# Graph layer with attention: queries held as three bf16 parts in 128 rows, weighted values in a buffer of their own, slot indices copied by GpSimd

## The chip, the cores and the metric

One core of one Trainium2 chip runs the whole program in one launch. The metric is the device time of that core in microseconds (us), the median of several runs.

## The reference, cut to what matters

There are 3125 nodes of 256 features and 50000 edges, sorted by their target `dst`. After a layer norm come two attention layers of this form, and behind them a feed-forward part with eight experts, which the change doesn't touch:

```python
q, k, v = x @ Wq + bq, x @ Wk + bk, x @ Wv + bv     # (n, 4 heads, 64)
e = edge_attr @ We                                   # (50000, 4, 64), 194 inputs
kj, vj = k[src] + e, v[src] + e
logits = einsum('ehc,ehc->eh', q[dst], kj) / 8
m = segment_max(logits, dst); ex = exp(logits - m[dst])
out = segment_sum(vj * ex / segment_sum(ex, dst)[dst], dst) + x @ Ws + bs
```

## The kernel before, in words

**Node blocks** (`node_blocks`, called with kind "first" and "middle", ahead of each layer's edge pass) run over the 25 blocks of 128 nodes. TensorE turns the block (L719, L720) and multiplies it with the joined weights of k, v, q and skip (L728); VectorE adds the bias (L660) into `outs`, a ring of two. SP stores k and v as one row of `kv_table` and the skip part (L577). The queries stay in SBUF as fp32 in `k["q"]`, shape [128, 50, 256]: one entry per window of 64 nodes, held twice, in rows 0 to 63 and in rows 64 to 127. ScalarE copies the half that is in its rows already (`keep_q`, L706), SP moves the other by two DMAs (L580). In both phases SP also issues, in the blocks 8 to 12, the first group's loads for the edge pass (`first_group`). In the first phase the setup of the edge tables runs beside it: GpSimd's `pool_step` makes an index (L348) and gathers with it (L350) once a block.

**Edge pass** (`edge_pass`, once a layer). The edges are cut into 440 slots of up to 128 edges whose targets lie in one window of 64 nodes. Ten slots make a group, which is five pairs; one stage of the loop handles pair by pair the group u and finishes group u-1. There are 44 stages a layer. The work of a pair, by engine:

- SP (`load_next`, once a stage for group u+1): the slots' source indices `si` (L214, an SBUF to SBUF copy of 128x10 numbers), the local targets `drow` in two DMAs of 64 rows (L209), and ten feature tiles `ft` (L219), each after a load of the tile's number from `slots` into a register (L203). Then five stores of partial sums (L833). All of it stands in one queue in program order.
- GpSimd: two indirect DMAs (L872) fetch the rows of `kv_table` of the pair's two slots into `work`. They wait until the sums of the pair that used this part of `work` two groups earlier are done (`s_sum`).
- TensorE, in this order: `features` of the pair after next (L902, four fp32 matmuls of 112 rows by 256 columns, eight records), `queries` of the next pair (L914, L917), `sums` of an earlier pair (L929). `queries` spreads each node's query to its edges, with a one-hot matrix `hotT` as weights; slot 0 of the pair uses rows 0 to 63 and the window's entry in `k["q"]`, slot 1 rows 64 to 127 and `q_odd`. It waits for `s_prod` of the last pair, since the PSUM buffer `ps_q` isn't doubled, and for `s_odd`.
- ScalarE: `odd_queries` (L1000) copies the second slot's window into `q_odd`; `weigh` (L982) multiplies the value columns with the weights of the four heads, eight instructions a pair, from and to `work`; `evacuate` (L992) takes the sums out of PSUM.
- VectorE: `join` (L1040, gathered row plus edge part), `product` (L1051) with the queries, `logits` (L1058); once a stage two scans, the maxima, `windows` (L1090) and `turned_hot` (L1097), which makes `hotT` for the next group from `drow`.

`stages` writes the first three stages and the last two out and puts the others into a hardware loop, two stages a turn.

Of the kernel before, what the change touches and what calls it, by code (L numbers as in the profile page):

```python
# [39 lines left out]
KAT, VAT = 8, 8 + D  # L40
# [46 lines left out]
def kernel_program(nc, a):  # L87
    with ExitStack() as ctx:
# [11 lines left out]
             "chain_same": keep("chain_same", [P, T]), "chain_new": keep("chain_new", [H, 2, T]),  # L100
# [6 lines left out]
        k.update(q=flags("q", [P, 2 * NB, D]), dst_col=flags("dst_col", [P, S]),  # L107
# [66 lines left out]
class EdgeLoads:  # L174
# [6 lines left out]
    def __enter__(self):  # L181
# [6 lines left out]
        self.drow = sb("drow", [P, 2, PAIRS, P], BF16)  # L188
# [10 lines left out]

    def tile_of(self, sp, u, i, p):  # L200
        col = self.column(u, i, p)
        col = slice(col, col + 1) if isinstance(u, int) else ds(col, 1)
        return sp.value_load(self.k["slots"][0:1, 0, col], min_val=0, max_val=T - 1)  # L203

    def rows_of_nodes(self, sp, u, par):
        for i in range(2):
            lo = self.column(u, i, 0)
            rows = self.tables["local"][lo:lo + PAIRS] if isinstance(u, int) else self.tables["local"][ds(lo, PAIRS)]
            sp.dma_start(self.drow[i * WIN:(i + 1) * WIN, par], rows[None].to_broadcast([WIN, PAIRS, P])  # L209
                         ).then_inc(self.s_dr[par], 16)  # L210

    def index(self, sp, u, par):
        col = slice(u * G, (u + 1) * G) if isinstance(u, int) else ds(u * G, G)
        sp.dma_start(self.si[:, par], self.k["src_col"][:, col]).then_inc(self.s_index[par], 16)  # L214
# [15 lines left out]
def setup_and_first(nc, a, tables, k, loads):  # L230
# [4 lines left out]
    with ExitStack() as ctx:  # L235
# [3 lines left out]
        ends, ended = sb("ends", [P, T]), sb("ended", [P, 2, T])  # L239
# [9 lines left out]
        dfb, at_i, begins = sb("dfb", [P, T], I32), sb("at_i", [P, T], I32), sb("begins", [P, T])  # L249
# [103 lines left out]
        def slot_rows(v, c):  # L353
# [4 lines left out]
            c.after(nc.vector.tensor_tensor(begins[:], dfb[:], at_i[:], ALU.add))  # L358
# [4 lines left out]
            for i in range(SC):  # L363
                nc.vector.tensor_scalar(begun[:, i], begins[0:SR], slot[:, i:i + 1], 0.0, ALU.is_le, ALU.add,
# [83 lines left out]

        def tensor_start(te):
            te.wait_ge(s_pool, 8)  # L450

        def tensor_turns(te, part_no):
# [17 lines left out]
            "vector_end": vector_end, "tensor_start": tensor_start, "tensor_turns": tensor_turns})  # L470
# [36 lines left out]
def node_blocks(nc, a, tables, k, kind, loads, beside=None, s_later=None):  # L507
# [4 lines left out]
    with ExitStack() as ctx:  # L512
        sb = lambda name, shape, dt=F32: ctx.enter_context(nc.sbuf_tensor(kind + "_" + name, shape, dt))
        sem = lambda name: ctx.enter_context(nc.semaphore(kind + "_" + name))
# [19 lines left out]
        s_q, s_apassed = sem("queries"), sem("apassed")  # L534
        s_st = [sem(f"stored{i}") for i in range(2)]
# [6 lines left out]
        def queries_of(j, half, rows):  # L542

            if isinstance(j, int):
                return k["q"][rows, 2 * j + half]
# [1369 lines left out]
```

## Time and profile before

| | us |
|---|---|
| median of 3 runs (2208.1 to 2209.51) | 2209.21 |
| profiled execution, its own time | 2207.72 |
| its span from first to last instruction | 2206.0 |
| busy: PE matmul, DVE, ACT, POOL | 1932.2, 1580.0, 1343.8, 1191.2 |

The profiled execution's own time is its span and 1.7 us around it. The two edge passes take about 0.14 to 0.90 ms and 1.04 to 1.80 ms of the span. Engines are PE (TensorE), PEld (its weight loads), DVE (VectorE), ACT (ScalarE), POOL (GpSimd); SPq is the instruction queue of SP, whose DMA issues aren't counted as busy. A row of a timeline gives start, length, engine, line, operation, tiles and count; rows that follow each other are merged, so that the length of a merged row takes in what lies between.

### The profile page before, as it was taken

Reading aid. Unit: us, or ns where it says so; the run is one execution under the profiler, and the core shown is the slowest. Engines: PE = TensorE matmul, PEld = TensorE weight load, DVE = VectorE, ACT = ScalarE, POOL = GpSimd, SP = SyncE. Lnnn points to the kernel's source line nnn. Section 1 sums busy time; section 2 is a strip of 40 time slices with the busy share of each in tenths; the row PEclk is TensorE's granted clock in tenths of the full one; section 3 lists DMA queues with packets and bytes.
Section 4 is the critical chain, followed back from the end, with each engine's and each line's share of the span. In section 5 each row is a group of like instructions: output and inputs, shape, how many; then the busy total and the mean of one; then the engine's idle time right before and its main releaser. Section 6 shows DMA issues by size and latency. Waiting matters only on the chain. (4 is left out here: it accounts for less than half of the span.)

```text
span 2206.0 us, 51506 instructions
## 1 busy us (share of the span) xinstructions
PE 1932.2 (88%) x9019; PEld 1179.8 (53%) x9020; DVE 1580.0 (72%) x2649; ACT 1343.8 (61%) x4751; POOL 1191.2 (54%) x1203
## 2 busy tenths in 40 slices
PE   5889999999999999498999999999999964399896
PEld 2346655555555555244565555555555544266654
DVE  7668888888888888565888888888888866522221
ACT  1228888887888887222588888888888853121111
POOL 3255655565656556243666556566555534255554
PEclk9999999999999999699999999999999975599998
DMA  5668888888888888665888888888888858523332
GB/s 174 172 195 251 256 255 250 249 251 246 257 249 255 250 246 252 204 193 174 259 246 252 249 254 254 253 253 257 252 251 257 246 180 279 175 44 54 52 53 32
DMA packets 344313, 470.45 MB, mean 213 GB/s; under 512 B 66427, under 2 KB 278883, under 8 KB 344262
## 3 DMA queue, kind: packets, MB, share of 16 engines
q0 software_dynamic: 85440, 230.94, 38.8%
q1 hardware_dynamic: 257982, 238.12, 34.5%
q10 hardware_dynamic: 840, 0.83, 0.1%
q8 instruction: 17, 0.28, 0.1%
q14 instruction: 34, 0.28, 0.0%
HBM read 393.44 MB, written 94.25 MB: 221 GB/s over the span
## 5 line engine op out<-in xcount | busy, mean ns | idle before, releaser
L872 POOL DMA_INDIRECT e_work<-kv_table,e_si x880 | 901.5, 1024 | 600.5 <-PE e_ps_s L929 310.5
L902 PE MATMUL e_ps_e<-e_we,e_ft 112*128 112x256 f32 x3520 | 883.7, 394 | 68.0 <-DMA e_ft<-in_ft 43.4
L982 ACT ACTIVATE e_work<-e_work 128x64 f32<-128x64 f32 x3440 | 868.1, 335 | 11.3
L902 PEld LDWEIGHTS e_ps_e<-e_we,e_ft 112*128 112x128 f32 x3520 | 638.0, 191 | 289.7 <-issue 155.2
L1040 DVE TENSOR_TENSOR e_work<-e_work,e_ps_e 128x1024 f32<-128x1024 f32 x440 | 534.0, 1214 | 47.5 <-DMA e_work<-kv_table,e_si 45.7
L1051 DVE TENSOR_TENSOR e_prod<-e_work,e_ps_q 128x512 f32<-128x512 f32 x440 | 297.9, 677 | 94.7 <-issue 93.5
L914 PE MATMUL e_ps_q<-q,e_hotT 64*128 x880 | 307.2, 429 | 15.7 <-issue 13.9
L1000 ACT COPY e_q_odd<-q 64x256 f32 x440 | 176.7, 402 | 223.8 <-issue 193.2
L917 PE MATMUL e_ps_q<-e_q_odd,e_hotT 64*128 64x256 f32 x880 | 307.5, 430 | 0.0
L1058 DVE TENSOR_REDUCE e_lg<-e_prod 128x8 f32<-128x512 f32 x440 | 299.3, 680 | 3.0
L929 PE MATMUL e_ps_s<-e_work,e_seg 128*64 128x264 f32 x1760 | 296.6, 418 | 1.7 <-issue 1.7
L914 PEld LDWEIGHTS e_ps_q<-q,e_hotT 64*128 64x128 f32 x880 | 130.0, 185 | 159.9 <-issue 159.9
L992 ACT COPY e_res<-e_ps_s 128x264 f32<-128x264 f32 x440 | 161.0, 366 | 69.6 <-PE e_ps_s L929 68.8
L929 PEld LDWEIGHTS e_ps_s<-e_work,e_seg 128*64 128x64 f32 x1760 | 89.0, 136 | 148.7 <-issue 144.0
L1844 ACT ACTIVATE x_hid<-x_ps_t 128x512 f32<-128x512 f32 x56 | 33.4, 597 | 209.5 <-PE x_ps_t L1803 209.5
L1756 POOL DMA_INDIRECT out<-x_y,x_rows x56 | 89.3, 1594 | 100.5 <-DMA out<-x_y,x_rows 71.9
L1867 DVE TENSOR_TENSOR x_pre<-x_ps_h,b 128x512 f32<-128x512 f32 x56 | 38.7, 692 | 143.8 <-PE x_ps_h L1793 143.8
L917 PEld LDWEIGHTS e_ps_q<-e_q_odd,e_hotT 64*128 64x128 f32 x880 | 130.0, 185 | 0.0
L1793 PE MATMUL x_ps_h<-w,x_zT 128*128 x224 | 111.2, 619 | 14.7 <-ACT x_zT L1838 12.2
L1097 DVE TENSOR_SCALAR e_hotT<-e_drow,own_n 128x640 f32<-128x640 bf16 x88 | 49.5, 562 | 98.3 <-DMA e_drow<-local_dst 90.7
L1813 PE MATMUL x_ps_y<-w,x_hid 128*128 x448 | 105.9, 379 | 0.8 <-ACT x_hid L1844 0.8
L1813 PEld LDWEIGHTS x_ps_y<-w,x_hid 128*128 128x128 f32 x448 | 85.1, 190 | 35.9 <-issue 27.3
(268 smaller groups left out, 1452.7 us busy)
## 6 DMA issues: line engine op xcount, KB each, us to landing
e_ft<-in_ft SPq DMA_DIRECT2D x880, 112.0 KB
partials<-e_res SPq DMA_DIRECT2D x440, 132.0 KB
e_drow<-local_dst SPq DMA_DIRECT2D x176, 80.0 KB
e_work<-kv_table,e_si POOLq DMA_INDIRECT x880
kv_table<-first_outs SPq DMA_DIRECT2D x25, 256.0 KB
kv_table<-middle_outs SPq DMA_DIRECT2D x25, 256.0 KB
w<-in_w1x SPq DMA_DIRECT2D x8, 512.0 KB, 7.8
w<-in_w2x SPq DMA_DIRECT2D x8, 512.0 KB, 8.0
```

The source lines that it names most:

```text
L872: nc.gpsimd.indirect_dma_start(work[:, par, i, p, KAT:SLOT], None, tables["kv"], bass.IndirectOffsetOnAxis(si[:, par, g:g + 1], 0), bounds ...
L902: mm = nc.tensor.matmul(ps_e[:, pair_slot(par, p), i], ft[:, par, i, p, c], we[:, c], start=(c == 0), stop=(c == 1))
L914: nc.tensor.matmul(ps_q[:, 0, 0:D], hotT[half_rows(0), par, p], k["q"][half_rows(0), ds(window, 1)].rearrange("p o d -> p (o d)"), start=T ...
L917: mm = nc.tensor.matmul(ps_q[:, 1, 0:D], hotT[half_rows(1), par, p], q_odd[half_rows(1), p], start=True, stop=True)
L929: mm = nc.tensor.matmul(ps_s[i * WIN:(i + 1) * WIN, pair_slot(par, p), 0:ROW], seg[:, par, i * PAIRS + p], work[:, par, i, p, 0:ROW], star ...
L982: mul = nc.scalar.activation(row[:, h * HW:h * HW + C], row[:, VAT + h * C:VAT + (h + 1) * C], ACT.Copy, scale=row[:, h * HW + C:(h + 1) * ...
L992: nc.scalar.copy(res[:, par, p], ps_s[:, pair_slot(par, p), 0:ROW]).then_inc(s_res, 1)
L1000: nc.scalar.copy(q_odd[half_rows(1), p], k["q"][half_rows(1), ds(window, 1)].rearrange("p o d -> p (o d)")).then_inc(s_odd, 1)
L1040: nc.vector.tensor_tensor(rows, rows, ps_e[:, pair_slot(par, p), :, None, :].to_broadcast([P, 2, 2, D]), ALU.add).then_inc(s_ee, 1)
L1051: nc.vector.tensor_tensor(prod[:, pair_slot(par, p)], work[:, par, :, p, KAT:VAT], ps_q[:, :, 0:D], ALU.mult).then_inc(s_prod, 1)
L1058: nc.vector.tensor_reduce(own, prod[:, pair_slot(par, p)].rearrange("p t (h c) -> p t h c", h=H), AX.X, ALU.add).then_inc(s_lg, 1)
L1813: mm = nc.tensor.matmul(ps_y[:, s, 0:D], hid[:, s, c * P:(c + 1) * P], k["w2"][:, ds(e, 1), c].rearrange("p o d -> p (o d)"), start=(c == ...
```

## The change

`k["q"]` becomes bf16, shape [128, 50, 2, 256]. A query is cut into three bf16 parts (upper 16 bits, upper 16 bits of the rest, and what is left). Rows 0 to 63 of an entry hold the first and the last part, rows 64 to 127 the middle part and zeros. `hotT` becomes bf16 for all ten slots in all 128 rows, so that two matmuls of 128 rows a slot add up the three parts.

In `node_blocks`, `keep_q` and its two DMAs give way to: a copy of the upper bits on ScalarE (`keep_hi`), the rest on GpSimd (`remainder`), a copy of its upper bits on ScalarE (`keep_mid`), the last part on GpSimd (first) or VectorE (middle) (`lowest`), and four DMAs a block on SP, issued two blocks late:

```diff
-                for half in range(2):
-                    own, other = rows_half(half), rows_half(1 - half)
-                    sp.dma_start(queries_of(j, half, other), outs[own, s, Q0:Q0 + D]).then_inc(s_st[s], 16)
+                if later(j):
+                    store_queries(j - 2, s)
+
+            def store_queries(j, s):
+                for done in (s_hi, s_mid, s_lowest):
+                    sp.wait_ge(done, j + 1)
+                for half in range(2):
+                    own = rows_half(half)
+                    sp.dma_start(queries_of(j, half, rows_half(0), slice(0, 2)), parts[own, s, HI:LOWEST + 1]
+                                 ).then_inc(s_sq[s], 16)
+                    sp.dma_start(queries_of(j, half, rows_half(1), slice(0, 1)), parts[own, s, MID:MID + 1]
+                                 ).then_inc(s_sq[s], 16)
...
+            def split(j, s, use):
+                remainder(nc.gpsimd, j, s)
+                lowest(nc.gpsimd, j, s, use)
...
+            def step(j, s, use):
+                beside["pool_step"](pool, j, s, use)
+                if later(j, 1):
+                    split(j - 1, 1 - s, use - 1 + s)
...
                         add_x(j - 4, j % 2)
+                        remainder(nc.gpsimd, j - 4, j % 2)
...
+            eng.tensor_tensor(rest[:, s], own, upper_bits(own), ALU.subtract).then_inc(s_rest, 1)
...
+            eng.tensor_tensor(parts[:, s, LOWEST], rest[:, s], upper_bits(rest[:, s]), ALU.subtract
+                              ).then_inc(s_lowest, 1)
...
+                nc.scalar.copy(parts[:, s, HI], upper_bits(outs[:, s, Q0:Q0 + D])).then_inc(s_hi, 1)
...
+                nc.scalar.copy(parts[:, s, MID], upper_bits(rest[:, s])).then_inc(s_mid, 1)
```

ScalarE also clears the zero part of `k["q"]` once, at the start. `back` (L660) no longer waits for the query DMAs, only for those of k, v and skip, and for `s_hi` and `s_rest`. The edge pass and its loads:

```diff
-        self.drow = sb("drow", [P, 2, PAIRS, P], BF16)
+        self.drow = sb("drow", [P, 2, G, P], BF16)
...
-        for i in range(2):
-            lo = self.column(u, i, 0)
-            rows = self.tables["local"][lo:lo + PAIRS] if isinstance(u, int) else self.tables["local"][ds(lo, PAIRS)]
-            sp.dma_start(self.drow[i * WIN:(i + 1) * WIN, par], rows[None].to_broadcast([WIN, PAIRS, P])
-                         ).then_inc(self.s_dr[par], 16)
+        rows = self.tables["local"][self.columns(u)].rearrange("g e -> (g e)")
+        sp.dma_start(self.drow[:, par].rearrange("p g e -> p (g e)"), rows[None].to_broadcast([P, G * P])
+                     ).then_inc(self.s_dr[par], 16)
...
-        ps_e, ps_q = ps("ps_e", [P, 2, 2, D]), ps("ps_q", [P, 2, 512])
+        ps_e, ps_q = ps("ps_e", [P, 2, 2, D]), ps("ps_q", [P, 2, 2, D])
...
-        hotT = sb("hotT", [P, 2, PAIRS, P])
-        q_odd = sb("q_odd", [P, PAIRS, D])
-        work = sb("work", [P, 2, 2, PAIRS, SLOT])
+        hotT = sb("hotT", [P, 2, G, P], BF16)
+        work, wt = sb("work", [P, 2, 2, PAIRS, SLOT]), sb("weighed", [P, 2, 2, PAIRS, ROW])
...
             def load_next(u, par):
-                loads.index(sp, u + 1, 1 - par)
...
-                        wait_alone(pool, s_sum, u * PAIRS + (p + 1 - 2 * PAIRS), s_ppassed)
+                        wait_alone(pool, s_wv, u * PAIRS + (p + 1 - 2 * PAIRS), s_ppassed)
...
+                if not is_last(u):
+
+                    if has_c:
+                        wait_alone(pool, s_ee, u * PAIRS, s_ppassed)
+                    nc.gpsimd.tensor_copy(si[:, 1 - par], group(k["src_col"], u + 1)).then_inc(s_taken, 1)
...
-                if not isinstance(u, int) or pair >= 1:
-                    wait_alone(te, s_prod, pair, s_tpassed)
-                wait_alone(te, s_odd, pair + 1, s_tpassed)
-                nc.tensor.matmul(ps_q[:, 0, 0:D], hotT[half_rows(0), par, p],
-                                 k["q"][half_rows(0), ds(window, 1)].rearrange("p o d -> p (o d)"),
-                                 start=True, stop=True)
-                mm = nc.tensor.matmul(ps_q[:, 1, 0:D], hotT[half_rows(1), par, p],
-                                      q_odd[half_rows(1), p], start=True, stop=True)
+                if not isinstance(u, int) or pair >= 2:
+                    wait_alone(te, s_prod, pair - 1, s_tpassed)
+                for i in range(2):
+                    for c in range(2):
+                        mm = nc.tensor.matmul(ps_q[:, pair_slot(par, p), i], hotT[:, par, i * PAIRS + p],
+                                              k["q"][:, ds(windows[i], 1), c].rearrange("p o d -> p (o d)"),
+                                              start=(c == 0), stop=(c == 1))
```

`odd_queries` and its calls go. `sums` reads `wt`, and `weigh`, the exponentials and the maxima write into `wt`; `weigh` reads `work`. TensorE now loads two window numbers a pair into registers instead of one. `work` loses its 8 leading columns. A few tables of the setup (`chain_same`, `chain_new`, `ended`) become bf16 and `begins` shares `dfb`.

## Rows read from the trace of the kernel before

**Rows 1.** The timeline of SP's queue over one stage of the edge pass

```profile
502.84 0.56 SPq L214 DMA_DIRECT2D e_si<-src_col  x1
503.60 1.16 SPq L209 DMA_DIRECT2D e_drow<-local_dst  x2
505.62 10.85 SPq L219 DMA_DIRECT2D e_ft<-in_ft  x10
516.80 2.94 SPq L833 DMA_DIRECT2D partials<-e_res  x5
519.97 0.56 SPq L214 DMA_DIRECT2D e_si<-src_col  x1
```

**Rows 2.** All waits of SP's queue, 190 to 870 us, then 1095 to 1770 us

```profile
SPq L833 <- ACT e_res L992: 0.5, 1, 0.5
...
SPq L833 <- ACT e_res L992: 3.5, 1, 3.5
```

**Rows 3.** Line 214 in both passes: ns min/median/max, first and last start

```profile
L214 SPq DMA_DIRECT2D e_si<-src_col x29: 561/561/565, 330.6 to 812.9; - x29
...
L214 SPq DMA_DIRECT2D e_si<-src_col x30: 563/566/568, 1253.2 to 1748.7; - x30
```

**Rows 4.** Line 209 on SP's queue, 330 to 830 us, in the same columns

```profile
L209 SPq DMA_DIRECT2D e_drow<-local_dst x58: 477/482/488, 331.4 to 814.3; - x58
```

**Rows 5.** Stretch view: length, busy PE, PEld, DVE, ACT, POOL, clock, DMA share, GB/s

```profile
300.00:840.00 540.00, 510.12 (x2572) 311.98 (x2570) 447.04 (x658) 435.04 (x1599) 323.31 (x314) 1.00 0.86 251
```

**Rows 6.** The timeline of TensorE in one stage

```profile
508.63 0.48 PE L914 MATMUL e_ps_q<-q,e_hotT 64*128 x1
...
509.27 0.67 PE L929 MATMUL e_ps_s<-e_work,e_seg 128*64 128x264 f32 x4
510.88 0.48 PE L902 MATMUL e_ps_e<-e_we,e_ft 112*128 112x256 f32 x1 [0.94 <-DMA e_ft<-in_ft]
```

**Rows 7.** Who waited for whom, 300 to 840 us: total us, times, longest

```profile
PE e_ps_e L902 <- DMA e_ft<-in_ft: 17.1, 19, 1.8
```

**Rows 8.** The timeline of TensorE in the routing part, the program's only bf16 matmuls

```profile
1914.99 2.52 PE L1704 MATMUL r_psperm<-scratch 128*128 128x112 bf16 x25 [3.22 <-DVE scratch L1678]
```

**Rows 9.** The stretch view of that part

```profile
1915.00:1917.00 2.00, 2.00 (x22) 2.00 (x23) 1.13 (x3) 0.00 (x0) 0.00 (x0) 0.50 0.00 0
```

**Rows 10.** Groups by line, whole span: count, busy us, mean ns, idle before and its ends

```profile
L872 POOL DMA_INDIRECT e_work<-kv_table,e_si x880 | 901.5, 1024 | 600.5 <-PE e_ps_s L929 310.5 <-issue 279.8 <-DMA e_si<-src_col 9.5
...
L1097 DVE TENSOR_SCALAR e_hotT<-e_drow,own_n 128x640 f32<-128x640 bf16 x88 | 49.5, 562 | 98.3 <-DMA e_drow<-local_dst 90.7 <-PEq L512 7.5
...
L610 POOL TENSOR_TENSOR middle_outs<-middle_outs,middle_x_in 128x256 f32<-128x256 f32 x25 | 20.4, 815 | 50.7 <-DVE middle_outs L660 50.7
...
L1743 POOL COPY x_rows<-perm 128x2 uint32 (+2 forms) x26 | 19.4, 744 | 7.8 <-POOLq L1567 7.8
```

**Rows 11.** The timeline of SP's queue in the middle node blocks

```profile
981.25 1.48 SPq L219 DMA_DIRECT2D e_ft<-in_ft  x2
...
1002.97 0.34 SPq L577 DMA_DIRECT2D kv_table<-middle_outs  x1
...
1003.99 1.13 SPq L580 DMA_DIRECT2D q<-middle_outs  x2
```

**Rows 12.** Waits of SP's queue in the middle node blocks, 940 to 1036 us

```profile
SPq L575 <- POOL middle_outs L610: 37.7, 18, 16.7
```

**Rows 13.** The stretch view of the middle blocks behind the loads

```profile
1000.00:1036.00 36.00, 35.95 (x96) 16.13 (x94) 23.04 (x41) 12.16 (x31) 13.93 (x16) 1.00 0.57 177
```

**Rows 14.** The timeline of GpSimd in the first node blocks

```profile
119.87 0.18 POOL L348 CAST su_idx<-su_tile 128x1 uint32 x1 [1.68 <-DVE su_upto L413]
120.88 0.96 POOL L350 DMA_INDIRECT su_inside<-in_dst,su_idx  x1 [0.82 <-POOL su_idx L348]
123.54 0.18 POOL L348 CAST su_idx<-su_tile 128x1 uint32 x1 [1.70 <-DVE su_upto L413]
```

**Rows 15.** The timeline of SP's queue at the end of the first node blocks

```profile
134.23 1.13 SPq L580 DMA_DIRECT2D q<-first_outs  x2
```

More of the change, by code:

```diff
@@ L198, in column, with columns @@
         return u * G + i * PAIRS + p
+    def columns(self, u):
+        return slice(u * G, (u + 1) * G) if isinstance(u, int) else ds(u * G, G)
     def tile_of(self, sp, u, i, p):
@@ L533, in node_blocks @@
         outs = sb("outs", [P, 2, 4 * D])
-        s_q, s_apassed = sem("queries"), sem("apassed")
-        s_st = [sem(f"stored{i}") for i in range(2)]
+        HI, LOWEST, MID = range(3)
+        parts, rest = sb("parts", [P, 2, 3, D], BF16), sb("rest", [P, 2, D])
+        s_hi, s_rest, s_mid, s_lowest = sem("hi"), sem("rest"), sem("mid"), sem("lowest")
+        s_st, s_sq = ([sem(f"{n}{i}") for i in range(2)] for n in ("stored", "queries"))
         Q0 = 2 * D
@@ L677, in blocks_on @@
                     beside["vector_step"](v, j - 2, s, use - 1)
+                if gather and later(j, 4):
+                    lowest(nc.vector, j - 4, s, use - 2)
             each(v, blocks_on, peel=2)
@@ L684, in _ @@
                     beside["vector_step"](v, NB - 2 + i, (NB - 2 + i) % 2, (NB - 2 + i) // 2 + 1)
+            if gather:
+                for j in range(NB - 4, NB):
+                    lowest(nc.vector, j, j % 2, j // 2 + 1)
             if beside:
@@ L904, in features, with queries @@
                 mm.then_inc(s_e, 1)
-            def queries(u, par, p, window):
+            def queries(u, par, p, windows):
                 pair = u * PAIRS + p
@@ L992, in evacuate @@
                 nc.scalar.copy(res[:, par, p], ps_s[:, pair_slot(par, p), 0:ROW]).then_inc(s_res, 1)
-            def odd_queries(u, p):
-                pair = u * PAIRS + p
-                window = window_of(act, u, 1, p)
-                if not isinstance(u, int) or pair >= PAIRS:
-                    wait_alone(act, s_q, pair - (PAIRS - 1), s_apassed)
-                nc.scalar.copy(q_odd[half_rows(1), p], k["q"][half_rows(1), ds(window, 1)].rearrange("p o d -> p (o d)")
-                               ).then_inc(s_odd, 1)
-            def odd_ahead(u, p):
-                if p + 2 < PAIRS:
-                    odd_queries(u, p + 2)
-                elif not is_last(u):
-                    odd_queries(u + 1, p + 2 - PAIRS)
             def stage(u, par, half2, has_a, has_c):
-                if isinstance(u, int) and u == 0:
-                    for p in range(2):
-                        odd_queries(0, p)
                 for p in range(PAIRS):
-                    if has_a:
-                        odd_ahead(u, p)
                     if has_c:
@@ L1102, in weigh @@
                 for i in range(2):
-                    row = work[:, par, i, p]
-                    sums = row[:, 0:MAXAT].rearrange("e (h x) -> e h x", h=H)
+                    sums = wt[:, par, i, p, 0:MAXAT].rearrange("e (h x) -> e h x", h=H)
                     mul = nc.vector.tensor_tensor(
-                        sums[:, :, 0:C], row[:, VAT:SLOT].rearrange("e (h c) -> e h c", h=H),
+                        sums[:, :, 0:C], work[:, par, i, p, VAT:SLOT].rearrange("e (h c) -> e h c", h=H),
                         sums[:, :, C:HW].to_broadcast([P, H, C]), ALU.mult)
```

111 lines of the change are left out of this document (73 added, 38 removed).

## The prediction

> **What bounds the kernel now.** The busy times of the page name TensorE, busy for 88% of the span. That is not the bound of the edge passes, so I read on: first the timeline of SP's queue over one stage, then the waits of that queue, then the stretch view, then TensorE's timeline.
>
> The reader should see in SP's timeline [rows 1] that the queue never rests: index copy at 502.84, targets at 503.60, ten feature loads from 505.62 to 516.47, five stores from 516.80 to 519.74, and the next index copy at 519.97, 17.13 us after the first. The gaps are register work ahead of each issue (loads of tile numbers, addresses). The waits settle it [rows 2]: over 680 us of the first pass this queue waited 0.5 us in all, and over 675 us of the second 3.5 us. A queue that waits for nobody sets the pace. Its period is (812.9 - 330.6)/28 = 17.22 us in the first pass and (1748.7 - 1253.2)/29 = 17.09 us in the second [rows 3], mean 17.16. TensorE on the other hand waits for features [rows 6, 7]: 0.94 us at 510.88 in this stage.
>
> How close are the others? The stretch of 540 us holds 31.4 stages, so that busy time a stage is TensorE 510.1/31.4 = 16.25 us, VectorE 14.2, ScalarE 13.9, GpSimd 10.3, and the DMA engines 0.86 x 17.2 = 14.8 us [rows 5]. GpSimd adds some 0.3 us between its ten gathers (idle ended by "issue", 279.8 us over 880 [rows 10]), which makes 13.5 us. So SP leads TensorE by only 0.9 us.
>
> **The edge stage after the change, SP.** The index copy goes. From its start to that of the targets are 0.76 us [rows 1]; about 0.15 us of address work in between stays with the targets' DMA, so 0.61 us go. The second targets' DMA goes: two take 1.16 us merged [rows 1] and one alone 0.48 us [rows 4], so 0.68 us go. The remaining one writes 128 rows instead of 64: its issue costs between nothing more and 0.48 us more (double). I take 0.05 us, since the index copy, with 128 rows of its own, takes 0.56 us [rows 3] against 0.48. Net: 0.61 + 0.68 - 0.05 = 1.24 us a stage, between 0.8 and 1.4 (all of the 0.76, and the new issue at the old price). Period: 17.16 - 1.24 = 15.92 us.
>
> **TensorE.** The queries of a pair take 0.64 us now, from 508.63 to 509.27 [rows 6], with both slots side by side. Afterwards there are four bf16 matmuls of 256 columns in a row. The only bf16 matmuls of this trace are 25 of 112 columns in 2.52 us, 0.10 each [rows 8], at a granted clock of 0.50, which is 1.2 GHz [rows 9]. The edge stages have a clock of 1.00, 2.4 GHz [rows 5]. Scaled: 0.10 x 256/112/2 = 0.115 us each, 0.46 for four. Add up to 0.10 us for the change from fp32 weights to others: 0.46 to 0.56 us, so 0.1 to 0.2 us less a pair. I take 0.12, so 0.6 us a stage: 16.25 - 0.6 = 15.65 us. That is just below SP's 15.92. The second window number costs only register work, which runs ahead of the array. The wait for the last product becomes a wait for the one before, which can only relax; the wait on `s_odd` goes. The bound from below is a queries cost of 0.43 (no gap at all), 15.2 us a stage.
>
> **VectorE, ScalarE, GpSimd.** `turned_hot` takes 562 ns for 640 elements [rows 10]; with 1280 it costs nothing more (if bf16 output halves the time per element) up to 0.56 us more. 14.2 + 0.56 = 14.8 us stays below 15.9, so the sum has nothing for it. ScalarE loses its query copies; it bounds nothing. Its eight `weigh` instructions a pair only get another output tile. GpSimd gets one copy of 128x10 numbers a stage: the copies of line 1743 take 744 ns in the mean [rows 10], so between 0.2 and 0.8 us, and 0.3 us for its wait. 13.5 + 1.1 = 14.6 us stays hidden. Its new wait for the joins of group u-1 is long over when ten gathers of group u have gone out. The gathers wait for weighing instead of the sums, one or two microseconds earlier; what that triggers is earlier gathers beside the feature loads.
>
> **DMA.** The index copy's 5 KB go, the targets grow from 160 KB to 320 KB a stage. The stage moves 251 GB/s x 17.2 us = 4.3 MB [rows 5], so this is 3.7% more: 14.8 x 1.037 = 15.3 us of engine time in a stage of 15.9 us, a share of 0.96. This is the tightest neighbour. For it, and for TensorE at 15.65, I take 0.04 us a stage off the gain: 1.20 us.
>
> How many stages are bound by SP? The two stretches [rows 2] hold 680/17.22 + 675/17.09 = 79; with some at the edges, 82 of 88. Gain 82 x 1.20 = 98 us. The first stage of each pass also starts an issue or two earlier, 1 us each: 100 us.
>
> **The node blocks, where the change costs.** SP has two query DMAs a block now, 1.13 us [rows 11]; four will take 2.3, so 1.15 us more. In an ordinary block SP needs 2.15 us (1002.97 to 1005.12 [rows 11]) and then 3.3, 3.5 with three more waits; TensorE, busy for 35.95 of 36 us [rows 13], sets a pitch of about 3.65 us. Hidden, barely. Not hidden:
> - the five blocks in which SP also issues two feature loads (1.48 us [rows 11]): 2.15 + 1.48 and the number loads are over 4 us already, more than 3.65, so SP bounds them. 5 x 1.15 = 6 us a phase.
> - the end: the queries go out two blocks late, so behind the last block's k and v stand three blocks' query DMAs, 12 instead of 2 [rows 15]: 10 x 0.57 = 5.7 us a phase.
>
> The check by SP's spare time: it waited 37.7 us in the middle blocks, 16.7 of it once at the start [rows 12], so 21 us are spare, and 25 x 1.15 = 29 us are added: 8 us over, which agrees with 6 to 12. In the first phase GpSimd has another job: 0.18 + 0.82 + 0.96 us for the gather [rows 14] and now two subtractions of about 0.82 (the addition of line 610 takes 815 ns [rows 10]) with two waits: 3.8 us a block against a pitch of 123.54 - 119.87 = 3.67 [rows 14]: 22 x 0.13 = 3 us. In the middle phase the one subtraction and VectorE's one (0.4 to 0.8 us on 23.04/9.9 = 2.3 us of a block [rows 13]) stay hidden. Clearing the zero part of the queries is hidden behind the first loads, when ScalarE has nothing else. Sum: 2 x 11.7 + 3 = 26 us, between 10 and 45.
>
> A page bears on the 0.82. The Trainium skill, page "SBUF — State Buffer", section "SBUF: two separate sides", says that VectorE and GpSimd lock a shared pair of ports for a whole instruction and that the loser is blocked. By it each new GpSimd operation could stand for one VectorE instruction more; the mean of 744 ns for tiny copies [rows 10] would fit that. With 0.6 us more for each of two, the first phase would cost 25 us more; this is inside the upper bound for the node blocks.
>
> **The sum.** 2207.7 - 100 + 26 = 2133.7 us for the profiled execution; the median of the runs stands 1.5 us above it: **2135 us**. A measurement of this kernel can tell about 0.2%, 4.4 us, from no change.
>
> **Rivals.**
> - A, the next resource takes over early: the DMA engines do not reach a share of 0.96, or features and gathers land later and TensorE waits. For it: 0.86 already, and TensorE waits for features even now [rows 7]. Against: SP's gain comes with earlier issues, and gathers are released earlier. If they stop at 0.92 the stage is 15.3/0.92 = 16.6 us: gain 0.56 x 82 = 46 us, so 2209 - 46 + 26 = 2189; between this and the forecast lie milder forms, 2160 to 2190.
> - B, slower: the place is `queries` on TensorE. The two slots no longer run side by side; if each of the four matmuls must also wait for its own weights (0.10 us, the whole pitch [rows 8] taken as a weight load), a pair costs 4 x (0.107 + 0.10) = 0.83 us, 0.19 more than now: stage 16.25 + 0.95 = 17.2 us, no gain, and 26 us of node blocks: 2235 us. It decides from the point where the stage gains less than 26/82 = 0.32 us, at 0.76 us for a pair's queries. Against it: 25 weight loads and 25 matmuls fit into 2.52 us [rows 8]. The Trainium skill, page "TensorE: Matmul & The Clock Gate", section "Part 3: Packing small matmuls — row/col tiling", speaks for it: matmuls with few rows should be placed in row groups of their own so that they run concurrently, which the change gives up. By that rule alone, at the same price each, a pair would take 1.28 us, and the stage 19.5.
> - C, nothing moves: the 128-row issue costs as much as both (0.48 more) and the rest goes to the node blocks: gain 0.8 x 82 = 66 less 45 leaves 21 us, 2188 us; a true zero (within 0.2%) needs A and C together.
> - D, better: the issue is no dearer, the node blocks hide more: 1.4 x 82 = 115, less 12: 2106 us.
>
> **Chances.** Forecast (2115 to 2160) 0.60; A and C, in their milder forms, 0.24, of which 0.03 within 0.2%; B 0.08; D 0.08. Faster by over 0.2%: 0.60 + 0.21 + 0.08 = 0.89; within: 0.03; slower: 0.08. The range goes from D's 2100 to the worse forms of A, 2185, and leaves out B and the tails.
>
> **What would show it.** In the profile after: no index copy on SP, one targets' DMA a stage, the period between them 15.9 us, and SP's queue still with almost no waits in the passes. If the period is 15.9 but SP waits, another engine has taken over. Queries of 0.46 to 0.56 us a pair. DMA share 0.93 to 0.96. Node blocks 8 to 12 at a pitch of 5.5 us, and 12 query DMAs at the end of each phase. A period above 16.5, or queries above 0.76 us, would prove the forecast wrong.

## The result and the profile after

The changed kernel takes 2187.43 us (median of 4 runs, 2182.64 to 2192.06) against 2209.36 us (4 runs, 2208.1 to 2211.9): a ratio of 0.990, 95% interval 0.989 to 0.991. The direction was forecast, the size was not: 2135 us were predicted and 2100 to 2185 as the range. The profiled execution took 2192.06 us for a span of 2190.3 us.

Where does the loss sit? First the edge stage, in SP's timeline (start, duration, line and instruction), then line 210 in each pass (duration min/median/max in ns, first and last start), then the stretch view (length, busy us of PE, PEld, DVE, ACT, POOL, clock, DMA share, GB/s):

```profile
516.23 0.35 SPq L210 DMA_DIRECT2D e_drow<-local_dst  x1
517.58 11.00 SPq L219 DMA_DIRECT2D e_ft<-in_ft  x10
528.88 2.81 SPq L903 DMA_DIRECT2D partials<-e_res  x5
531.96 0.35 SPq L210 DMA_DIRECT2D e_drow<-local_dst  x1
```

```profile
L210 SPq DMA_DIRECT2D e_drow<-local_dst x42: 350/355/432, 193.6 to 852.5; - x42
...
L210 SPq DMA_DIRECT2D e_drow<-local_dst x41: 349/354/433, 1102.6 to 1744.9; - x41
```

```profile
300.00:840.00 540.00, 519.59 (x2760) 348.09 (x2758) 478.75 (x710) 398.38 (x1546) 362.20 (x371) 1.00 0.97 280
```

This answers to [rows 1, 3, 5]: 658.9/41 = 16.07 us and 642.3/40 = 16.06 us a stage, where it was 17.22 and 17.09 and where 15.92 was forecast. Nothing is wrong there that would cost 52 us. The waits of SP's queue (total us, times, longest), 190 to 850 us, then 1095 to 1770, answer to [rows 2]:

```profile
SPq L210 <- DVE e_work L1098: 8.4, 1, 8.4
SPq L903 <- ACT e_res L1071: 5.3, 4, 2.6
...
SPq L903 <- ACT e_res L1071: 11.6, 7, 3.2
```

That is more than the 0.5 and 3.5 us before, but from 300 to 840 us SP waited for nothing.

Now the same view for the addition that ends each node block (25 a phase), of the kernel before and of the changed one:

```profile
L660 DVE TENSOR_TENSOR first_outs<-first_out,first_bias x25: 1215/1224/1226, 24.4 to 132.1; 128x1024 f32<-128x1024 f32 x25
...
L660 DVE TENSOR_TENSOR middle_outs<-middle_out,bias2nd x25: 1223/1224/1225, 944.2 to 1036.0; 128x1024 f32<-128x1024 f32 x25
```

```profile
L715 DVE TENSOR_TENSOR first_outs<-first_out,first_bias x25: 1215/1224/1225, 23.9 to 161.3; 128x1024 f32<-128x1024 f32 x25
...
L715 DVE TENSOR_TENSOR middle_outs<-middle_out,bias2nd x25: 1223/1225/1225, 932.0 to 1051.7; 128x1024 f32<-128x1024 f32 x25
```

The first phase grew from 107.7 to 137.4 us, the middle one from 91.8 to 119.7. From the last addition to the next pass's first targets' DMA of SP's stage list it was 6.7 and 6.5 us, and is now 12.6 and 15.0. Together with 0.5 us of an earlier start that is +71.5 us, where 26 were forecast. The whole balance, from one mark to the next in both profiled executions (the edge parts are 42 periods each, first to last targets' DMA of that list):

| part of the span | before, us | after, us | difference | forecast |
|---|---|---|---|---|
| start, first node blocks and end | 138.8 | 173.9 | +35.1 | +15 |
| edge pass 1 | 726.5 | 678.7 | -47.8 | -50 |
| chain, to the first middle block | 79.0 | 79.5 | +0.5 | 0 |
| middle node blocks and end | 98.3 | 134.7 | +36.4 | +12 |
| edge pass 2 | 723.8 | 678.2 | -45.6 | -50 |
| rest | 439.7 | 445.4 | +5.7 | 0 |

What a middle block now waits for is in ScalarE's timeline (the bracket is the idle time before the instruction and what ended it), beside SP's of the same stretch and the view of waits for 960 to 1052 us (total us, times, longest):

```profile
1026.85 0.40 ACT L769 COPY middle_parts<-middle_outs 128x256 bf16<-128x256 bf16 x1 [4.21 <-DMA q<-middle_parts]
1027.16 0.40 ACT L773 COPY middle_parts<-middle_rest 128x256 bf16<-128x256 bf16 x1
1027.47 0.38 ACT L758 ACTIVATE middle_zT<-middle_turn 128x256 f32<-128x256 f32 x1
1031.89 0.41 ACT L769 COPY middle_parts<-middle_outs 128x256 bf16<-128x256 bf16 x1 [4.05 <-DMA q<-middle_parts]
```

```profile
1027.73 0.49 SPq L616 DMA_DIRECT2D q<-middle_parts  x1
...
1029.64 0.51 SPq L618 DMA_DIRECT2D q<-middle_parts  x1
...
1032.79 0.49 SPq L616 DMA_DIRECT2D q<-middle_parts  x1
```

```profile
ACT middle_parts L769 <- DMA q<-middle_parts: 76.6, 18, 5.7
POOL middle_rest L568 <- issue: 48.9, 17, 4.2
DVE middle_parts L575 <- DMA q<-middle_parts: 27.5, 16, 3.1
```

Read them as one loop. The middle part of a block is copied by 1027.56 (line 773); SP issues that block's four query DMAs from 1027.73 to 1030.15; the last has landed at 1031.89, 1.74 us later; only then does ScalarE copy the next leading part (line 769), behind which the next middle part stands; SP starts again at 1032.79. One turn is 5.06 us, and each turn is one block. Before, from 1002 us on, no engine waited for a query DMA, SP waited for others [rows 12], and TensorE was busy throughout [rows 13]. Only in the blocks with feature loads did VectorE wait for query DMAs (940 to 1036 us of the kernel before):

```profile
DVE middle_outs L660 <- DMA q<-middle_outs: 8.1, 4, 3.1
```

TensorE's granted clock, which was 1.00 from 944 to 1036 us, is 0.96 from 960 to 1052 now, where TensorE is busy for only 69.0 of 92 us. The products of a block take 592 ns each in the median as before, so the lower clock explains little of it at most. In the first phase one period alone, between the eighth and the ninth addition, went from 12.7 to 18.4 us; this is 5.7 of the 29.7.

### The profile page after: what moved, and what is told of

It is laid out like the page before. It is cut to its first block and busy times, and to the rows that moved or that the text cites. A ratio compares the mean times of both kernels' runs of the same rounds, so it can differ in the third digit from the quotient of the medians.

```text
span 2190.3 us, 50704 instructions
## 1 busy us (share of the span) xinstructions
PE 1878.3 (86%) x9019; PEld 1217.8 (56%) x9020; DVE 1590.3 (73%) x2674; ACT 1165.6 (53%) x4312; POOL 1280.1 (58%) x1364
## 5 line engine op out<-in xcount | busy, mean ns | idle before, releaser
L944 POOL DMA_INDIRECT e_work<-kv_table,e_si x880 | 926.9, 1053 | 465.1 <-issue 287.9
L1061 ACT ACTIVATE e_weighed<-e_work,e_weighed 128x64 f32<-128x64 f32 x3440 | 867.6, 337 | 2.8
L1008 PE MATMUL e_ps_s<-e_weighed,e_seg 128*64 128x264 f32 x1760 | 297.0, 418 | 1.0 <-issue 0.9
L992 PE MATMUL e_ps_q<-q,e_hotT 128*128 x1760 | 272.0, 274 | 20.4 <-issue 19.1
L992 PEld LDWEIGHTS e_ps_q<-q,e_hotT 128*128 128x128 bf16 x1760 | 170.2, 97 | 125.5 <-issue 60.4
L1008 PEld LDWEIGHTS e_ps_s<-e_weighed,e_seg 128*64 128x64 f32 x1760 | 90.2, 136 | 86.0 <-issue 60.7
L798 PE MATMUL first_out<-first_w,first_zT 128*128 128x512 f32 x200 | 98.6, 639 | 0.0
L798 PE MATMUL middle_out<-w2nd,middle_zT 128*128 128x512 f32 x200 | 94.7, 619 | 0.0
L1155 DVE TENSOR_SCALAR e_hotT<-e_drow,own_n 128x1280 bf16<-128x1280 bf16 x88 | 49.2, 559 | 34.7 <-DMA e_drow<-local_dst 20.6
L1804 POOL DMA_INDIRECT x_zg<-z_table,x_rows x56 | 55.8, 996 | 29.9 <-issue 15.9
```

Of the source, the lines that this page charges most:

```text
L798: mm = nc.tensor.matmul(ps_out[:, s, b], zT[:, s, c], w[:, c, b * 512:(b + 1) * 512], start=(c == 0), stop=(c == 1))
L944: nc.gpsimd.indirect_dma_start(work[:, par, i, p, KAT:SLOT], None, tables["kv"], bass.IndirectOffsetOnAxis(si[:, par, g:g + 1], 0), bounds ...
L992: mm = nc.tensor.matmul(ps_q[:, pair_slot(par, p), i], hotT[:, par, i * PAIRS + p], k["q"][:, ds(windows[i], 1), c].rearrange("p o d -> p ...
L1008: mm = nc.tensor.matmul(ps_s[i * WIN:(i + 1) * WIN, pair_slot(par, p), 0:ROW], seg[:, par, i * PAIRS + p], wt[:, par, i, p], start=True, s ...
L1061: mul = nc.scalar.activation(row[:, h * HW:h * HW + C], values[:, h * C:(h + 1) * C], ACT.Copy, scale=row[:, h * HW + C:(h + 1) * HW])
```

## Experiments

All runs are timed against the kernel before on the same chip; ratios are to it, and the changed kernel's is 0.990. The chips differ a little (the kernel before takes 2204.3 to 2209.4 us), so a few us between the medians of different groups of runs mean nothing. Two theories for the node blocks stood at first. **Theory 1**: a loop through the two places of `parts`, in which the landing of the query DMAs stands. **Theory 2**: SP's own issue time.

**Node blocks, first four runs.** The control writes the 25 blocks out without loops. The second run then takes the wait for landed queries away by giving the parts more room:

```
-        parts, rest = sb("parts", [P, 2, 3, D], BF16), sb("rest", [P, 2, D])
+        mids, rest = sb("mids", [P, 4, D], BF16), sb("rest", [P, 2, D])
+        own_x = (xin if norm else x_in)
...
```

The leading and the lowest part go into `own_x[:, j]`, read as bf16. The third also issues both DMAs of the second half on ScalarE's queue (`nc.scalar.dma_start`, six blocks late); the fourth goes back to loops and two places and has two DMAs a block:

```
-                    sp.dma_start(queries_of(j, half, rows_half(0), slice(0, 2)), parts[own, s, HI:LOWEST + 1]
...
-                    sp.dma_start(queries_of(j, half, rows_half(1), slice(0, 1)), parts[own, s, MID:MID + 1]
+                    sp.dma_start(queries_of(j, half, slice(0, P), slice(0, 2)), parts[:, s, HI:LOWEST + 1]
...
```

> The changed kernel with the 25 node blocks of both phases written out instead of looped; nothing else differs. It is the control for the next two runs. Every theory expects the changed kernel's time, 2187 us within 6: the middle blocks stay at 5.0 us each (119.7 us from first to last addition), the first ones at 137 us.

> Node blocks written out; the parts of the queries no longer have two places: the leading and the lowest part go into the block's own input rows (dead by then), the middle part into four places. Theory 1 (a loop through two places: the copy of the leading part waits until the query DMAs of two blocks before have landed, and ScalarE's next root and turned rows stand behind it): the middle blocks fall from 119.7 to 95-100 us, the first from 137 to 115-122 us, the whole to about 2147 us. Theory 2 (SP's own issue time, 2.4 us of four query DMAs a block, sets the pitch): at most 5 us gained, 2182 us.

> As the run before, and the two query DMAs of each block's second half issued on ScalarE's queue. Theory 1: little more than the run before, 3 to 10 us from the issues after the last block, about 2140 us. Theory 2: this is where the gain comes, 1.2 us a block for 50 blocks, 50 to 60 us below the run before's 2182. A third view (ScalarE's own issues hold its root and turned rows): slower than the run before.

> The changed kernel with two query DMAs of 128 rows a block in place of four of 64: the same places are written (rows 64 to 127 with wrong values), with more bytes. Theory 1: the chain from addition to landed queries is shorter by about 1.3 us for two blocks, 0.65 us x 50 = 32 us, and about 2.5 us at each phase's end: 2150 us. Theory 2: 1.3 us a block, 65 us and the ends: 2120 us. Theory 3 (the bytes of the query DMAs and DMA sharing set the pitch): no gain or slower, 2187 us or more.

| run | median us | ratio (interval) | first additions | middle additions | gaps behind |
|---|---|---|---|---|---|
| changed kernel | 2187.4 | 0.990 (0.989 to 0.991) | 137.4 | 119.7 | 12.6, 15.0 |
| written out | 2180.0 | 0.986 (0.985 to 0.988) | 136.3 | 119.1 | 12.3, 14.5 |
| more places | 2144.5 | 0.972 (0.970 to 0.973) | 116.9 | 99.8 | 15.2, 14.5 |
| and two queues | 2126.8 | 0.963 (0.961 to 0.964) | 113.8 | 90.4 | 8.9, 10.1 |
| two DMAs | 2131.3 | 0.966 (0.964 to 0.968) | 119.4 | 99.0 | 9.8, 10.6 |

More places alone give back 35.5 us against the control: the wait for the landing is real. It was not the whole: another 18 us came from the second queue, more than theory 1 expected, and two DMAs gained 56 us where it expected 37. In the run with more places SP waited 1.1 us in 960 to 1000 us, so that once the loop is gone SP's list sets the block. The control itself lies 7 us below the changed kernel, of which only 2 are in the node blocks; I have no cause for the rest.

**Queries first.** If the loop runs through the addition, the query DMAs should not stand behind it:

```
+                if later(j):
+                    store_queries(j - 2, s)
                 sp.wait_ge(s_out, j + 1)
...
-                if later(j):
-                    store_queries(j - 2, s)
```

> The changed kernel with one thing moved in SP's list of a node block: the four query DMAs of two blocks before stand ahead of the wait for this block's sums, not behind it. Same issues, same two places, same loops. Theory 1 (the loop addition - issues - landing - copy - root - next addition sets the block): the addition drops out of the loop, so the first blocks fall from 137 to 115-125 us and the middle ones from 120 to 98-105 us, the whole to 2145-2155 us. Theory 2 (SP's issue time of 3.3 to 4.8 us a block): no change, 2180-2187 us. A third possibility, that SP now waits for parts while the kv rows stand ready behind: slower than 2187 us.

2188.3 us, ratio 0.993 (0.991 to 0.995); additions 136.7 and 119.8 us. Nothing moved, so theory 1 as stated was wrong. Its trace showed the same turn of 5.0 us as above, with the addition nowhere in it. What closes the loop is the order of two copies in ScalarE's program.

**Middle part first.** The two statements change places, and nothing else; the second run adds one store on ScalarE's queue (see below):

```
+                if later(j, 4):
+                    keep_mid(j - 4, s)
                 if later(j, 3):
                     keep_hi(j - 3, 1 - s, use - 2 + s)
-                if later(j, 4):
-                    keep_mid(j - 4, s)
```

> Two statements of ScalarE's program change places: the copy of the middle part of a block stands ahead of the copy of the leading part of the block after it; the rest, loops, two places and SP's list with it, is the changed kernel. Theory 1a (new, from the run with the queries first: the loop is one block long, because a block's middle part is copied only behind the next block's leading part, which waits for landed queries: landing 1.85 us + copies 0.6-0.8 + four issues 2.4 = 5.05 us a block): the loop falls apart into one of two blocks, the middle blocks fall from 119.7 to 96-103 us, the first ones from 137 to 114-120 us, the whole to about 2147 us. Theory 2 (SP's issue time a block): no change, 2185 us.

> The swap of the run before and one store of sums a stage on ScalarE's queue, nothing else: 2147 - 42 = 2105 us by theory 1a; 2145 us by theory 2.

2164.5 us, ratio 0.981 (0.978 to 0.983), and 2126.7 us, 0.965 (0.963 to 0.967). The swap gains 23 us, and the middle additions fall from 119.7 to 106.3 us, the first from 137.4 to 130.0. Theory 2 alone, which had no change, is out; theory 1a is borne out in kind and half in size (the additions became 21 us shorter, and 0.990 to 0.981 is 20 us). The loop of one block is broken, but ScalarE still waits for landed queries ahead of its turned rows, here in that run's timeline:

```profile
990.70 0.41 ACT L769 COPY middle_parts<-middle_outs 128x256 bf16<-128x256 bf16 x1 [3.02 <-DMA q<-middle_parts]
991.08 0.38 ACT L758 ACTIVATE middle_zT<-middle_turn 128x256 f32<-128x256 f32 x1
991.36 0.40 ACT L773 COPY middle_parts<-middle_rest 128x256 bf16<-128x256 bf16 x1
995.02 0.40 ACT L769 COPY middle_parts<-middle_outs 128x256 bf16<-128x256 bf16 x1 [3.26 <-DMA q<-middle_parts]
```

The turn is 4.3 us now instead of 5.06, and the middle part is copied right after the turned rows. In the middle blocks it is SP that holds the rest: all waits of its queue from 960 to 1028 us of this run are

```profile
SPq L605 <- POOL middle_outs L653: 1.5, 3, 0.6
```

In the ordinary blocks behind 1003 us 3.8 to 4.4 us lie between one store of k and v and the next, with 0.6 us of waits in all. So behind the loop stands theory 2's issue list, at some 4 us a block. What of the first phase's remaining 22 us over the kernel before belongs to landing and what to SP was not separated.

**The edge stage: what sets it.** Four edits: the index DMA back on SP; one, then two of the five stores of sums on ScalarE's queue (`PAIRS - 2` in place of `PAIRS - 1` for two); and feature DMAs of half the bytes.

```
+                if p >= PAIRS - 1:
+                    act.wait_ge(s_res, pair + 1)
...
+                    nc.scalar.dma_start(rows, res[:, par, p]).then_inc(s_st[par], 16)
```

```
-            sp.dma_start(self.ft[:, par, i, p],
-                         self.a["ft"][ds(t, 1)].rearrange("o r c e -> r (o c) e")).then_inc(self.s_ft[par][p], 16)
+            sp.dma_start(self.ft[:, par, i, p, 0],
+                         self.a["ft"][ds(t, 1), :, 0].rearrange("o r e -> r (o e)")).then_inc(self.s_ft[par][p], 16)
```

> The changed kernel with the index DMA back in SP's list and no copy on GpSimd: one issue of 0.61 us more a stage. If SP's issue list still sets the stage of 15.9 to 16.1 us: stages of 16.6 to 16.7 us, 86 x 0.6 = +50 us, 2237 us. If DMA engines at a share of 0.97 (or TensorE at 0.97) set it now: +0 to 10 us, at most 2197 us.

> The changed kernel with one of the five stores of sums a stage issued on ScalarE's queue, so SP's list is shorter by 0.55 us. SP bound: stages of 15.4 to 15.5 us, 86 x 0.5 = -43 us, 2144 us. DMA engines or TensorE next: the stage has only 0.2 to 0.4 us left to give, 15 to 35 us at most, 2155 to 2187 us. ScalarE has 26% idle and should not be late.

> Two of the five stores on ScalarE's queue, SP's list shorter by 1.1 us. SP bound would give 2100 us; DMA engines at 0.97 of 16.1 us (15.6 us of work a stage) or TensorE (611 of 631 us, 15.6 us a stage) give no more than the run with one store, within 6 us of it.

> The changed kernel with each of the ten feature DMAs of a stage carrying half its bytes (the second half of the edge features is left out, and the first is multiplied twice, so TensorE has the same work); the number of issues is the same. SP bound: the stage falls by less than 0.2 us, 2170 to 2187 us. DMA engines bound: the feature DMAs are about half of 4.5 MB a stage, so the stage would fall to the next limit, SP's 15.9 us at the most and nothing below it; the DMA share falls to 0.75. So the stage's mean beyond 15.9 us (now 16.1) tells what DMA contention adds.

> One store of sums a stage on ScalarE's queue and feature DMAs of half the bytes. With one store moved the stage was 15.60 us, with DMA engines at 1.00 and TensorE busy 533 of 540 us; SP's list is about 15.4 us. If the DMA engines set the 15.60: 15.2-15.4 us, 10 to 30 us below 2145. If SP's list or TensorE sets it: within 0.1 us of 15.60, 2140-2150 us.

| run | median us | ratio (interval) | stage, pass 1 and 2 |
|---|---|---|---|
| changed kernel | 2187.4 | 0.990 (0.989 to 0.991) | 16.16, 16.15 |
| index on SP | 2233.0 | 1.011 (1.009 to 1.014) | 16.65, 16.64 |
| one store moved | 2145.2 | 0.971 (0.968 to 0.973) | 15.61, 15.60 |
| two stores moved | 2154.8 | 0.976 (0.974 to 0.979) | 15.75, 15.72 |
| half features | 2189.7 | 0.990 (0.988 to 0.993) | 16.19, 16.23 |
| one store moved, half features | 2147.2 | 0.974 (0.972 to 0.976) | 15.66, 15.62 |

(Stages here are the mean of the 42 periods of a pass between the marks of the balance, the slow ones at its start with them.) SP's list still sets the stage: 0.6 us more on it costs 46 us, 0.55 us less gains 42. The stretch view from 300 to 740 us, first of the changed kernel, then half features, one store moved, and both:

```profile
300.00:740.00 440.00, 423.19 (x2249) 283.75 (x2249) 390.29 (x577) 324.59 (x1260) 294.68 (x302) 1.00 0.97 279
```

```profile
300.00:740.00 440.00, 421.53 (x2233) 281.74 (x2231) 386.21 (x572) 322.33 (x1252) 289.92 (x300) 1.00 0.83 241
```

```profile
300.00:740.00 440.00, 434.32 (x2337) 294.45 (x2334) 405.06 (x600) 339.69 (x1308) 298.04 (x314) 1.00 1.00 290
```

```profile
300.00:740.00 440.00, 432.98 (x2321) 292.62 (x2320) 402.05 (x594) 338.08 (x1302) 296.10 (x312) 1.00 0.85 251
```

The DMA share falls from 0.97 to 0.83, and from 1.00 to 0.85, and the time does not follow. The prediction's "tightest neighbour" was none. The likely one is TensorE: with one store moved it is busy 434.3 of 440 us. SP is no longer the bound with two stores moved, as its waits from 300 to 840 us show, first with one store moved, then with two:

```profile
SPq L903 <- ACT e_res L1071: 1.9, 5, 0.6
...
SPq L903 <- ACT e_res L1066: 31.6, 35, 1.9
```

No run lightens TensorE's work, so that it takes over is argued from its share. Why the second store costs 10 us, where a mere change of bound would cost nothing, is open.

**SP's first read.** The timeline leaves out SP's register reads of slot numbers. The view by line shows them (ns min/median/max, 300 to 840 us), before and after:

```profile
L203 SPq TENSOR_LOAD <-slots x315: 263/269/297, 300.6 to 839.2; - x158
```

```profile
L206 SPq TENSOR_LOAD <-slots x336: 262/270/1024, 300.0 to 839.8; - x168
```

The median is the same, the maximum is not. By place in the stage's list the mean of the first read, right behind the targets' DMA, is 585 ns and that of the nine others 267 to 274; before, all ten lay at 265 to 273. Three runs asked why: TensorE reading one window number a pair, the wide DMA split into two of 64 rows, and the DMA moved behind the features.

```
-                return [window_of(te, u, i, p) for i in range(2)]
+                return [window_of(te, u, 0, p)] * 2
```

```
+        for i in range(2):
+            sp.dma_start(self.drow[i * WIN:(i + 1) * WIN, par].rearrange("p g e -> p (g e)"),
+                         rows[None].to_broadcast([WIN, G * P])).then_inc(self.s_dr[par], 16)
```

> The changed kernel with TensorE reading one window number a pair instead of two (the second slot's queries are taken from the first slot's window, so they are left out in effect); nothing changes on SP. In the changed kernel SP's reads of slot numbers last 0.303 us in the mean against 0.271 before, 32 of 336 between 0.35 and 1.02 us, 0.32 us a stage. If TensorE's doubled reads cause that: SP's mean back at 0.27-0.28 us, stages of 15.85 us, -20 us, about 2165 us. If not (something else of the new schedule): SP's mean stays near 0.30 us and the time within 8 us of 2185.

> The one drow DMA of 128 rows a stage becomes two of 64 rows (same bytes, 0.45 us more of issue by the rows). In the changed kernel SP's first read of a slot number behind it lasts 0.585 us in the mean, the nine others and all ten of the kernel before 0.27. If that stall belongs to the one wide DMA (SP's next read waits for its descriptors): the read falls to 0.27-0.3, the stage grows by only 0.15 us, 2200 us. If it belongs to something else: the read stays at 0.5-0.6 and the stage grows by 0.45-0.5 us, 2225-2230 us.

> The drow DMA moves behind the ten feature DMAs of its stage, so that a wait for sums and stores follow it and no read of a slot number. If the stall of 0.3 us belongs to the wide DMA and reads alone suffer from it: the stage falls by 0.3 us, 2160-2165 us, as long as the hot rows are not late (drow issued 11.5 us later, 4 us ahead of the next stage). If any instruction behind it is delayed: no change. If the first read is long for its place at the start of the stage: it stays at 0.55-0.6 us and the time at 2185 us. A rival: hot rows late, slower by 1 us a stage and more.

One window number: 2179.7 us, 0.988 (0.986 to 0.990), first read 582 ns: that TensorE reads twice as many numbers is not the cause. Two DMAs: 2232.6 us, 1.012 (1.011 to 1.014), stage 16.6 us, first read 319 ns. So the stall goes when the DMA is split, as expected, but each of the two issues now takes 0.529 us in the mean where 0.48 was assumed, and the stage grows by 0.45 us, not 0.15: both halves of that expectation missed. With the DMA behind the features the first read is 275 ns:

```profile
L206 SPq TENSOR_LOAD <-slots x208: 263/270/303, 299.8 to 833.8; - x104
```

That looks as if the long read belonged to its place behind this DMA, but the other runs don't agree. With the index DMA back the first read takes 422 ns behind the same DMA (whose issue takes 458 there), with one store moved 461, and with two stores moved 339, while there the third read, behind a feature DMA, takes 401 in the mean and up to 755. Nearly every long read falls into an issue of a GpSimd gather: in the changed kernel, from 300 to 840 us, none of the 60 reads clear of such an issue was over 350 ns, and 32 of 276 beside one were. In the kernel before none was, beside a gather or not (longest 297 ns). What lengthens the reads is therefore open; the run with the DMA behind the features can't tell, since its stages are slow and its DMA share is only 0.57. The time of that run is 3044.3 us, 1.380 (1.377 to 1.383): VectorE waited 187.9 us for the targets in 20 stages of 300 to 840, SP itself 209.1 us for sums, and the stage became 26.1 us, at a granted clock of 0.82. I had allowed one microsecond and more for late hot rows; it was ten.

**Together.** More places, two queues for the queries, one store moved:

> The two edits that gained most together: the node blocks of n3 (own input rows and four middle places, half of the query DMAs on ScalarE's queue) and one store of sums a stage on ScalarE's queue. They act in different phases, so the gains add: 2126.8 - 42 = 2085 us, node blocks 114 and 90 us, stages 15.6 us.

2084.9 us, ratio 0.946 (0.944 to 0.948): 5.4% below the kernel before and (0.946/0.990) 4.4% below the changed one. Its additions take 111.2 and 91.4 us and its stage 15.62 us; in the middle blocks TensorE is busy again for 87.3 of 90 us, and from 300 to 740 us it is busy for 434.8 of 440 us:

```profile
942.72 3.60 PE L824 MATMUL middle_out<-w2nd,middle_zT 128*128 128x512 f32 x8
946.15 0.27 PE L815 MATMUL middle_turn<-ident,middle_z 128*128 128x128 f32 x1
946.26 0.27 PE L816 MATMUL middle_turn<-ident,middle_z 128*128 128x128 f32 x1
946.37 3.60 PE L824 MATMUL middle_out<-w2nd,middle_zT 128*128 128x512 f32 x8
```

## Why the prediction was wrong

- **SP bounds the stage, before and after: right.** It waited 13.7 us in 660 us of the first pass and 11.6 in 675 us of the second; the runs with one issue more or less confirm it.
- **SP's stage term: right but for one price.** 1.24 us were forecast, 1.10 measured. The wide targets' DMA was priced at 0.05 us over a narrow one. Its issue takes 0.355 us against 0.48, which is 0.12 less, and the read behind it 0.31 more: 0.19 over, where 0.05 stood. That 0.14 us is the difference. The sum took 1.20, so 0.10 a stage or 8 us over 82 stages are missing; the passes fell short by 6.6 (93.4 instead of 100), as all 84 periods gained, not 82. This is small beside what profiles of the same code differ by: in six runs with the same edge pass the two passes took 1342 to 1361 us together, against 1356.9 here. Putting the index DMA back costs 46 us of the 50 that 0.61 us would make.
- **TensorE: right.** A pair's queries take 0.53 to 0.59 us (0.46 to 0.56 forecast). TensorE is busy 423.2/440 x 16.15 = 15.5 us a stage against 15.65. Rival B did not occur. From the rule of the Trainium skill, page "TensorE: Matmul & The Clock Gate", section "Part 3: Packing small matmuls — row/col tiling", the prediction had estimated 1.28 us for a pair that gives up the concurrent row groups; the trace does not bear that price out.
- **DMA: the share was right (0.96 forecast, 0.97), its role wrong.** It needed no allowance, and rival A, which rested on it, is refuted by the runs with half the feature bytes. That the time fell into A's band of 2160 to 2190 is no evidence for A. Nor is it any for C, whose number, 2188 us, was met by luck: C has 66 us gained and 45 lost, where 93 were gained and 71.5 lost.
- **GpSimd: right in the edge stage and the first blocks.** The index copy takes 0.20 us and hides. The Trainium skill, page "SBUF — State Buffer", section "SBUF: two separate sides", says that VectorE and GpSimd take a shared pair of ports for a whole instruction, VectorE when it runs in a two-port mode or has two inputs in SBUF. In the first blocks the subtractions take 0.61 to 0.63 us in the mean, beside VectorE's work as without it, less than the 0.82 taken, so they show no such cost (groups by line, 90 to 161 us: count, busy us, mean ns, idle before):

```profile
L575 POOL TENSOR_TENSOR first_parts<-first_rest 128x256 bf16<-128x256 f32 x15 | 9.2, 612 | 7.7 <-DMA q<-first_parts 6.3 <-POOL first_rest L568 1.0
L568 POOL TENSOR_TENSOR first_rest<-first_outs 128x256 f32<-128x256 f32 x14 | 8.8, 631 | 0.2
```

  The middle blocks do show a cost, on VectorE. Its line 701 has two inputs in SBUF and takes 424 ns in the first three blocks, where GpSimd has no addition (line 653) under way. Beside such an addition it takes 717 to 831 ns, and 1125 to 1271 where the addition starts 0.1 to 0.24 us behind it. TensorE waits for this line. The kernel before has the same median to 5%, with 833 ns at most, so the difference is one of timing; how much it adds to the middle blocks was not measured. Line 701 here, then the same line (647) of the kernel before (ns min/median/max):

```profile
L701 DVE TENSOR_TENSOR middle_z<-middle_joined,skip x25: 424/757/1271, 923.3 to 1039.5; 128x256 f32<-128x256 f32 x25
...
L647 DVE TENSOR_TENSOR middle_z<-middle_joined,skip x25: 424/721/833, 936.1 to 1026.9; 128x256 f32<-128x256 f32 x25
```

- **Node blocks: the step that failed.** The text had "Hidden, barely" for ordinary blocks, because 3.3 to 3.5 us of issues fit into a pitch of 3.65, and it checked this by SP's spare time. Both are sums of busy time on one queue. The change also added waits on ScalarE and VectorE for landed query DMAs, and these appear in no term. In the order of ScalarE's program they tie issue (2.4 us), landing (1.7 to 1.9) and copies (0.7 to 0.9) into one turn a block: 5.06 us against 3.82 before in the mean. The forecast had 26 us; it was 71.5. Its bound of 45 from above, made of the same terms, could not hold it either. The five middle blocks with feature loads, singled out as the ones that pay, did so as forecast: their additions went from 977.1 to 1000.5 us before and from 972.5 to 1002.5 after, 6.6 us more for 5.75. It was the other 19 periods, priced at nothing, that took 21.3 us more, 1.1 us each. A second miss lies in the same step: SP's own list was priced at 3.3 to 3.5 us a block, without the register work up to the next store. With hardly a wait it takes 3.8 to 4.4 (the run with the middle part first), above the pitch of 3.65, so it wasn't hidden even without the loop; written out and with more places it takes 3.6.
- **The end of each phase** was forecast at 5.7 us and measured at 5.9 and 8.5.
- **The rest of the kernel** took 5.7 us more, for which there was no term; it took 439.1 to 445.4 us in the runs with this same code behind the second pass, so I ascribe none of it to a cause.

Of the 58 us that the profiled execution missed by, 45.5 lie in the node blocks, 6.6 in the edge stages, the remaining 6 in the rest.

## What to carry to other kernels

When a change puts a result into a buffer of two places that a DMA empties, draw the loop before adding up queues: who writes the place, who issues, when it has landed, who waits for that, and what stands behind the waiting instruction in its engine's program. If the writer of one block's last piece stands behind the writer of the next block's first piece, two places work like one. Whether a resource with a share near 1.00 bounds is learnt by halving its load, not from the share.

## What the runs showed of the hardware

- SP's register read behind one 128-row broadcast DMA (2560 bytes a row) took 585 ns in the mean, up to 1024, against 270 for the others, but 339 to 461 behind the same DMA in three runs with other stage lists; the long ones fell beside issues of GpSimd's gathers. Split in two, the DMAs took 529 ns each and the read 319. The cause is open.
- The mean busy share of the DMA engines stood at 0.97 and 1.00 where half the feature bytes brought no gain (medians 2 us up in both pairs).
- A store issued from ScalarE's queue instead of SP's was worth 42 us, the second one -10 us.
- A VectorE instruction with both inputs in SBUF (line 701) took 424 ns alone and up to 1271 beside a GpSimd addition.
